# Graph attention kernel: one score product for two heads, one product for the weight sums of four tiles, and the edge types' product moved

### Which function is being tuned?

```python
# first graph network, one of three layers: H = 4 heads of DH = 64
Q = (h @ Wq.T + bq).reshape(-1, H, DH)
K = (h @ Wk.T + bk).reshape(-1, H, DH)
V = (h @ Wv.T + bv).reshape(-1, H, DH)
scores = jnp.einsum('ehd,egd->ehg', Q[src], K[tgt]) / jnp.sqrt(jnp.float32(DH))
attn = jax.nn.softmax(scores, axis=-1)
msg = jnp.einsum('ehg,egd->ehd', attn, V[tgt]).reshape(-1, HID)
msg = msg + Ee[et]                       # three edge types
proj = msg @ Wo.T + bo
m = jax.ops.segment_sum(proj, src, num_segments=n_nodes)
hidden = jax.nn.relu(_layer_norm(hidden + m, ln_g[l], ln_b[l]))
...
# second graph network: per edge and head one weight from a score,
# and per source node the weighted sum of feats[dst] over its edges,
# divided by the sum of the weights
```

### What does the change do?

1. Scores: `q` gets one more axis of two. The queries of the even heads lie in partitions 0 to 63 and those of the odd heads in 64 to 127; each half now has its own 64 columns, and the other half's partitions of those columns are set to zero once, ahead of the layer. One product over 128 partitions with 128 columns replaces two over 64 partitions with 64 columns. ScalarE makes 16 copies of 64 partitions per batch in place of 8 copies of 128. The order of the score banks changes from (e, i) to (i, e), and readers follow it.
2. Edge types: the product of edge embeddings with `Wo` and the addition of `bo` move from the start of the node update to the end of attention, into the PSUM of `kT_ps`.
3. Pooling: the sums of weights of a batch are two products with 128 columns, behind those of all four tiles, in place of eight with 32 columns.

```diff
--- before.py
+++ after.py
@@ -199,7 +199,8 @@
     flat, y = qT[:, 0, :], qT[:, 2, 0:2 * CT * D].rearrange("p (j u d) -> p j u d", j=2, u=CT)
     at = [(H + n) * D for n in range(4)]
     return (flat[:, 0:H * D].rearrange("p (h d) -> p h d", h=H), flat[:, at[0]:at[1]], flat[:, at[1]:at[2]], flat[0:3, at[2]:at[3]],
-            flat[0:DH, at[3]:at[3] + 3 * H].rearrange("p (h n) -> p h n", h=H), qT[0:3, 1, :], y[:, 0], y[:, 1])
+            flat[0:DH, at[3]:at[3] + 3 * H].rearrange("p (h n) -> p h n", h=H), flat[0:3, at[3] + D:at[3] + 2 * D],
+            qT[0:3, 1, :], y[:, 0], y[:, 1])
 
 
 def first_gathers(pool, rows, table, slot_dst, loaded, last_row, batches):
@@ -1100,7 +1101,7 @@
     with ExitStack() as st:
         def s(name, shape, dt=F32):
             return sb("ae_" + name, shape, dt, st)
-        q = s("q", (P, FEW, BT, H, W))
+        q = s("q", (P, FEW, BT, 2, H, W))
         sel = s("sel", (P, FEW, BT, W), BF16)
         kT = s("kT", (P, BT, 2, P))
         own = s("own", (P, 2, H, BT * H))
@@ -1114,15 +1115,15 @@
         kT_ps = pb(st, "kT_ps", (P, BT, 2, P))
         sc_ps = pb(st, "sc_ps", (P, 2, 2, 2, BT * HW))
         out_ps = pb(st, "out_ps", (P, 2, 512))
-        with phase(nc, "ae", "turn", "q_ready", "sel_ready", "kT_ready", "kT_copied",
+        with phase(nc, "ae", "turn", "q_clear", "q_ready", "sel_ready", "kT_ready", "kT_copied",
                    "scores_ready", "own_ready", "top_ready", "low_ready", "exp_ready", "z_ready", "rz_ready",
-                   "att_ready", "weights_ready", "sums_ready", "added", "weights_loaded", ends=(loaded,)) as (block, m):
+                   "att_ready", "weights_ready", "sums_ready", "added", "weights_loaded", "ew_ready", ends=(loaded,)) as (block, m):
 
             @block.sync
             def _(sp):
                 one = bass.ds(layer, 1)
-                wo, gam, bet, bo, ee, types, _, _ = update_parts(qT)
-                sp.wait_ge(m.q_ready, BATCHES * ROW)
+                wo, gam, bet, bo, ee, _, types, _, _ = update_parts(qT)
+                sp.wait_ge(m.q_ready, BATCHES * 2 * ROW)
                 sp.dma_start(ee[:, :, :], t["Ee"][one].rearrange("a p h n -> p (a h) n")).then_inc(m.weights_loaded, 16)
                 sp.dma_start(wo[:, :, :], t["Wo"][one].rearrange("a p h n -> p (a h) n")).then_inc(m.weights_loaded, 16)
                 sp.dma_start(bo[:, :], t["bo"][one].rearrange("a p n -> p (a n)")).then_inc(m.weights_loaded, 16)
@@ -1163,8 +1164,10 @@
                     if after(b, FEW):
                         act.wait_ge(m.scores_ready, b - FEW + 1)
                     for u in range(BT):
-                        act.activation(q[:, k % FEW, u, :, 0:WL], qT[:, :, bass.ds(rows[u], WL)], ACT.Copy).then_inc(m.q_ready, 1)
-                        act.activation(q[:, k % FEW, u, :, WL:W], qT[:, :, bass.ds(rows[BT + u], WH)], ACT.Copy).then_inc(m.q_ready, 1)
+                        for e in range(2):
+                            half = slice(e * DH, (e + 1) * DH)
+                            act.activation(q[half, k % FEW, u, e, :, 0:WL], qT[half, :, bass.ds(rows[u], WL)], ACT.Copy).then_inc(m.q_ready, 1)
+                            act.activation(q[half, k % FEW, u, e, :, WL:W], qT[half, :, bass.ds(rows[BT + u], WH)], ACT.Copy).then_inc(m.q_ready, 1)
 
                 def step(b, n, k):
                     if not isinstance(b, int) or b + 1 < BATCHES:
@@ -1207,7 +1210,7 @@
                     if new:
                         v.wait_ge(m.scores_ready, b + 1)
                         v.tensor_reduce(own[:, j, :, :].rearrange("p g x -> p (g x)"),
-                                        sc_ps[:, j, :, :, :].rearrange("p e i (x w) -> p (e i x) w", w=W),
+                                        sc_ps[:, j, :, :, :].rearrange("p i e (x w) -> p (i e x) w", w=W),
                                         axis=AX.X, op=ALU.max).then_inc(m.own_ready, 1)
                     if old:
                         v.wait_ge(m.exp_ready, b)
@@ -1241,12 +1244,17 @@
                                             bc(att[:, jo, 2 * f:2 * f + 2, :, :].rearrange("p u g h -> p u (g h)"), 3, W),
                                             bc(sel[:, ko % FEW, 2 * f:2 * f + 2, :], 2, GH), ALU.mult).then_inc(m.weights_ready, 1)
 
+                for e in range(2):
+                    v.memset(q[(1 - e) * DH:(2 - e) * DH, :, :, e, :, :], 0.0).then_inc(m.q_clear, 1)
                 batches(v, 0, BATCHES, SETS, step)
                 step(BATCHES, None, BATCHES % SETS)
                 for b in (BATCHES - 2, BATCHES - 1):
                     rows = tile_rows(nc, mybir.EngineType.DVE, tile_row, b)
                     for n in range(ROW):
                         add(b, b % SETS, rows, n)
+                _, _, _, bo, _, ew, _, _, _ = update_parts(qT)
+                v.wait_ge(m.ew_ready, 1)
+                v.tensor_tensor(ew, kT_ps[0:3, 0, :, :].rearrange("p i n -> p (i n)"), bo, ALU.add)
 
             @block.tensor
             def _(pe):
@@ -1261,20 +1269,18 @@
                 def scores(b, n, k):
                     if after(b, 2):
                         pe.wait_ge(m.own_ready, b - 1)
-                    for e in range(2):
-                        for i in range(2):
-                            pe.matmul(sc_ps[:, k % 2, e, i, :], ident_big[:, :], bc(marks[:, bass.ds(b * BT, BT), :], 2, H),
-                                      start=i == 0, stop=False)
-                    pe.wait_ge(m.q_ready, b * ROW + ROW)
+                    for i in range(2):
+                        for e in range(2):
+                            pe.matmul(sc_ps[:, k % 2, i, e, :], ident_big[:, :], bc(marks[:, bass.ds(b * BT, BT), :], 2, H),
+                                      start=e == 0, stop=False)
+                    pe.wait_ge(m.q_ready, b * (2 * ROW) + 2 * ROW)
                     for u in range(BT):
                         if u % 2 == 0:
                             pe.wait_ge(m.kT_copied, b * 2 + (u // 2 + 1))
                         for i in range(2):
-                            for e in range(2):
-                                rows = slice(e * DH, (e + 1) * DH)
-                                last = pe.matmul(sc_ps[:, k % 2, e, i, u * HW:(u + 1) * HW], kT[rows, u, i, :],
-                                                 q[rows, k % FEW, u, :, :].rearrange("p h w -> p (h w)"),
-                                                 start=False, stop=u == BT - 1 and i == 1)
+                            last = pe.matmul(sc_ps[:, k % 2, i, :, u * HW:(u + 1) * HW], kT[:, u, i, :],
+                                             q[:, k % FEW, u, :, :, :].rearrange("p e h w -> p e (h w)"),
+                                             start=False, stop=u == BT - 1)
                     last.then_inc(m.scores_ready, 1)
 
                 def sums(b, n, k):
@@ -1284,9 +1290,9 @@
                         o = out_ps[:, k % 2, u * HW:(u + 1) * HW]
                         for i in range(2):
                             for e in range(2):
-                                head, at = 2 * i + e, 2 * e + i
+                                head = 2 * i + e
                                 last = pe.matmul(o[e * DH:(e + 1) * DH, :], kv[:, k, u, D + head * DH:D + (head + 1) * DH],
-                                                 wgt[:, k % 2, u, at * H:(at + 1) * H, :].rearrange("p h w -> p (h w)"),
+                                                 wgt[:, k % 2, u, head * H:(head + 1) * H, :].rearrange("p h w -> p (h w)"),
                                                  start=i == 0, stop=i == 1)
                     last.then_inc(m.sums_ready, 1)
 
@@ -1298,23 +1304,28 @@
                         sums(b - 2, None, (k - 2) % SETS)
 
                 transposes(0, 0, 0)
+                pe.wait_ge(m.q_clear, 2)
                 batches(pe, 0, BATCHES - 1, 3, step)
                 step(BATCHES - 1, (BATCHES - 1) // SETS, (BATCHES - 1) % SETS)
                 for b in (BATCHES - 2, BATCHES - 1):
                     sums(b, None, b % SETS)
+                wo, _, _, _, ee, _, _, _, _ = update_parts(qT)
+                pe.wait_ge(m.weights_loaded, 96)
+                for h in range(H):
+                    last = pe.matmul(kT_ps[0:3, 0, :, :].rearrange("p i n -> p (i n)"), ee[:, h, :], wo[0:DH, h, :], start=h == 0, stop=h == H - 1)
+                last.then_inc(m.ew_ready, 1)
 
 
 def node_update(nc, t, sb, pb, g):
 
     hid, eps, totals = g["hid"], g["eps"], g["totals"]
-    wo, gam, bet, bo, ee, types, y, yn = update_parts(g["qT"])
+    wo, gam, bet, _, _, ew, types, y, yn = update_parts(g["qT"])
     with ExitStack() as st:
         def s(name, shape, dt=F32):
             return sb("nu_" + name, shape, dt, st)
-        ew = s("ew", (3, D))
         stats, mv, std, rstd = ln_buffers(s)
-        ew_ps, prod = pb(st, "ew_ps", (P, 512)), pb(st, "nu_prod", (P, 3, 512))
-        with phase(nc, "nu", "ew_ready", "ew_done", "hid_back", "used", "added+dve", "turn",
```

(16 more changed lines are left out.)

### What does the profiler show before the change?

The page is one execution under the profiler, slowest core; times in us unless marked ns, Lnnn a source line. Parts: engine busy times, 40 slices in busy tenths (PEclk is TensorE's granted clock), DMA queues, the critical chain, the costliest instruction groups (busy, mean ns, idle before and its releaser), DMA issues. The chain is left out here.

```text
span 4953.8 us, 110710 instructions
## 1 busy us (share of the span) xinstructions
PE 3502.2 (71%) x36105; PEld 2735.9 (55%) x36105; DVE 2734.0 (55%) x8902; ACT 1429.5 (29%) x5904; POOL 2421.5 (49%) x2373
## 2 busy tenths in 40 slices
PE   3666553778877787788777877778785646666677
PEld 3444342466766646666665566666563535555666
DVE  7666666366666545666665466666542424444523
ACT  0222220233333214333331333333222212222122
POOL 2666656455555325555550455555203466666201
PEclk9999855898899898989998899999987755555589
DMA  1110002445555314555550355555214633333100
GB/s 60 44 39 27 1 1 69 147 138 150 145 151 152 108 65 135 150 149 150 152 149 34 122 153 150 151 153 149 69 33 160 129 80 86 86 86 86 29 27 21
DMA packets 209056, 493.69 MB, mean 100 GB/s; under 512 B 73145, under 2 KB 97301, under 8 KB 207880
## 3 DMA queue, kind: packets, MB, share of 16 engines
q0 software_dynamic: 149120, 429.71, 31.5%
q1 hardware_dynamic: 59799, 62.33, 4.1%
HBM read 430.59 MB, written 62.94 MB: 100 GB/s over the span
## 5 line engine op out<-in xcount | busy, mean ns | idle before, releaser
L1142 POOL DMA_INDIRECT kv<-kv_table,slot_dst x1200 | 1218.2, 1015 | 926.0 <-PE out_ps L1288 626.4
L1288 PE MATMUL out_ps<-hid,kv 128*64 128x64 f32 x9984 | 545.1, 239 | 442.4 <-issue 407.5
L1288 PEld LDWEIGHTS out_ps<-hid,kv 128*64 128x64 f32 x9984 | 428.0, 148 | 585.4 <-issue 538.6
L1209 DVE TENSOR_REDUCE ae_own<-sc_ps 128x64 f32<-128x1024 f32 x312 | 381.9, 1224 | 633.6 <-DMA nodes_placed<-rows,node_pos 581.8
L1275 PE MATMUL sc_ps<-ae_q,ae_kT 64*128 64x64 f32 x9984 | 683.2, 291 | 18.5 <-ACT ae_kT L1151 18.5
L1275 PEld LDWEIGHTS sc_ps<-ae_q,ae_kT 64*128 64x128 f32 x9984 | 638.7, 204 | 91.8 <-ACT ae_kT L1151 49.3
L741 POOL DMA_INDIRECT edge_records<-rec_c,idx x416 | 424.4, 1020 | 362.2 <-ACT rec_c L501 237.3
L1193 DVE TENSOR_TENSOR totals<-totals,out_ps 128x32 f32 x2496 | 445.8, 179 | 209.9 <-DVE totals L1193 3.4
L1151 ACT ACTIVATE ae_kT<-kT_ps 128x512 f32<-128x512 f32 x624 | 340.9, 594 | 712.0 <-remote 589.9
L1890 POOL DMA_INDIRECT kv<-feature_table,slot_dst x412 | 420.9, 1022 | 219.4 <-DMA kv<-kv_table,slot_dst 117.5
L2009 PE MATMUL pe_out<-pe_wgt,kv 128*64 128x16 f32 x3328 | 275.3, 269 | 193.1 <-issue 126.0
(11 more groups left out here) (444 smaller groups left out, 5654.7 us busy)
## 6 DMA issues: line engine op xcount, KB each, us to landing
kv<-kv_table,slot_dst POOLq DMA_INDIRECT x1248
et_w<-in_EW SPq DMA_DIRECT2D x56, 192.5 KB
expert_in<-kv SPq DMA_DIRECT2D x14, 512.0 KB
et_xs<-expert_in SPq DMA_DIRECT2D x56, 128.0 KB, 3.7
expert_out<-et_o POOLq DMA_DIRECT2D x56, 128.0 KB, 3.7
edge_records<-rec_c,idx POOLq DMA_INDIRECT x416
kv<-feature_table,slot_dst POOLq DMA_INDIRECT x416
nodes_placed<-kv SPq DMA_DIRECT2D x12, 512.0 KB
```

Of the source, the lines that this page charges most:

```text
L1142: pool.indirect_dma_start(kv[:, b % SETS, u, :], None, kv_d, bass.IndirectOffsetOnAxis(ap=slot_dst[:, b * BT + u:b * BT + u + 1], axis=0), ...
L1209: v.tensor_reduce(own[:, j, :, :].rearrange("p g x -> p (g x)"), sc_ps[:, j, :, :, :].rearrange("p e i (x w) -> p (e i x) w", w=W), axis=A ...
L1288: last = pe.matmul(o[e * DH:(e + 1) * DH, :], kv[:, k, u, D + head * DH:D + (head + 1) * DH], wgt[:, k % 2, u, at * H:(at + 1) * H, :].rea ...
```

### What were the times without the change?

| | |
|---|---|
| time before, median of 3 runs | 4951.7 us (4951.08 to 4953.25) |
| profiled execution, its own time | 4955.7 us |
| its span | 4953.8 us |
| TensorE matmuls busy | 3502.2 us, 71% of the span, 36105 records |
| TensorE weight loads busy | 2735.9 us, 55% |
| VectorE busy | 2734.0 us, 55%, 8902 instructions |
| GpSimd busy | 2421.5 us, 49%, 2373 instructions |
| ScalarE busy | 1429.5 us, 29%, 5904 instructions |
| granted TensorE clock, mean | 0.829 of full speed |

### Did it help?

New time over old: 0.963, so faster.

The changed kernel takes 4761.0 us (median of 8 runs, 4758.2 to 4777.1) against 4949.4 us of 8 runs of the kernel before: a ratio of 0.963, interval 0.9615 to 0.9643, so 188 us less. The profiled execution took 4760 us, its span is 4758.1 us.

What follows compares the result with a forecast made beforehand. TensorE was taken to bound the attention layers. 4951.7 us less 125 (scores), 5 (pooling) and 9 (edge types) gave about 4813 us, put at 4830 us as part of the gap may have other causes; range 4650 to 4985.

Steps and rivals of the forecast that it cites:

- GpSimd is held back by the sums, a batch takes 7.1 us against 4 x 1.0 us for its gathers, TensorE bounds it: Attention: GpSimd waits once per batch for TensorE's sums; about 7.1 us per batch against 4 x 1.0 us for gathers.
- Sixteen records of 128 columns take as long as 32 of 64, 2.0 us: Attention scores: time follows columns, row halves seem not to overlap, so 16 records of 128 columns again take 2.0 us.
- Fewer records shrink the gap in the sums by 125 us: Attention sums: 32 fewer of about 152 instructions shrink the 1.1 us gap by a third to a half, 125 us.
- ScalarE's eight copies more hide: Attention: eight more ScalarE copies, up to 1.7 us per batch, hide in the kT copy's idle time, 2.4 us each.
- Pooling 5 us, edge types 9 us: Pooling's ones products lose 12 of 16 records per batch, 5 us; moving the edge types' product saves together 9 us.
- The strongest way to the other side, side by side halves that a full product loses: Attention: if halves ran partly side by side, full products cost 0.5 us more per batch, about 5090 us; slower 0.20.
- the sum, 4813 us: Whole kernel: 4951.7 us less 125, 5 and 9 us for scores, pooling and edge types, about 4813 us.
- the likeliest case, 4830: Whole kernel: 4830 us, set above the sum as part of the gap may be something other than late instructions.

### Why was the prediction right in its direction and 69 us short?

The forecast was 4830 us (4650 to 4985), faster at 0.7; 4761 us was measured.

The main cause: in attention GpSimd issues four gathers per batch of 512 edge slots, which take it about 5 us, and while it does so TensorE is held some 50 records into its batch (the first gap in the sums, the products of weights and values, comes at record 51 before and 50 after; from there on only a few records at a time get through) and its signals reach the others late. What TensorE still has to do afterwards stands between one batch's gathers and the next. The change takes 16 of 76 records out ahead of that point, so 5 records of the sums are left behind the signal of the transposed keys in place of 15. GpSimd idles a median 1.41 us between batches in place of 1.97: 0.31 us of that from the fewer records behind that signal, and 0.26 us because the signal itself came earlier after the last gather, 0.76 us in place of 1.02; the four gathers took 0.14 us longer, so a batch is 0.42 us shorter. GpSimd's wait for the sums fell from 626.4 to 431.8 us in all. The gathers are shown to be part of it: with them left out, the kernel before took 4330.5 us and the changed one 4316.2, at 4.95 and 4.94 us per batch. So is the number of products: with 16 one-column products added to the changed kernel it took 4861.2 us, and with each score product cut in two again, over all 128 partitions, 4904.7 us.

- *GpSimd is held back by the sums, a batch takes 7.1 us against 4 x 1.0 us for its gathers, TensorE bounds it.* The wait is right and is the row that moved. The gathers cost more than that: 4.91 us from the start of the first to the end of the fourth, with 0.3 us between two. That TensorE by itself bounds the batch is wrong: without gathers the same products fit in 4.95 us, and VectorE bounds.
- *Sixteen records of 128 columns take as long as 32 of 64, 2.0 us.* Right (1.93 us before, 1.79 after), by luck, as the reason was wrong. I took it that time follows columns and that the two row halves do not overlap. With two products of 64 columns over all 128 partitions, 32 records took 3.52 us: 110 ns for a record. So before the change the two halves of a pair did run side by side: in the trace the two start 3 to 7 ns apart, and the pairs about 112 ns apart. A full record of 128 columns takes 112 ns as well. The Trainium skill, "TensorE: Matmul & The Clock Gate", section "LDWEIGHTS (loading the stationary operand)", says that a weight load takes the columns of the weights over 1.2, in ns, whatever the rows; for 128 that gives an estimate of 107 ns, and the 110 to 112 ns measured here agree.
- *Fewer records shrink the gap in the sums by 125 us.* This is the step that failed, and the term that was too small: 125 us for the scores' part, which measured 158 us. That the gap shrinks by a third to a half had no working behind it, as 32 instructions fewer of 152 are a fifth. The idle time for "issue" ahead of the sums' products did fall by 132 us (407.5 to 275.2), so the size of the term came out near by luck, but that time is a sign of the hold and no cost of its own: in the kernel with two products per pair it fell to 157.7 us while the time rose by 144. And the instructions were not late: without gathers the same ones ran with no idle time put down to "issue". What counts is the time between two batches' gathers, 0.56 us less at the median. The median batch is 0.42 us shorter, which gives 131 us in 312 batches. Another 27 us of the attention's gain lie in stretches at the clock's lower level (1.2 GHz), which the forecast did not consider: the 58 batches that touched one took 7.37 us on average before, against 6.86 for the others, and 76 such batches took 6.48 against 6.45 after.
- *ScalarE's eight copies more hide.* Right as far as the traces show: the copies of queries rose from 540 to 1098 us busy, 1.8 us per batch, the idle time ahead of the copy of kT fell from 712 to 300, and the time still fell. Their cost alone was not measured.
- *Pooling 5 us, edge types 9 us.* 9 and 14 us by the run with the scores' change alone, the second as the difference of two profiles; with the gathers left out of both kernels the attention stages differed by only 7 us with that product included. In pooling GpSimd's gathers were busy 421 us of 659 before, with 96 us between them and only 118 us of other waits ahead of them, so there was little to gain; this is read from the trace and was not tested.
- *The strongest way to the other side, side by side halves that a full product loses.* The halves did overlap, but a full record is no slower than a pair.

Of the 69 us, 33 are the scores' term, 4 the pooling and 5 the edge types; 17 are the step from the sum, 4813 us, to the likeliest case, 4830, which was taken for gaps of other causes; and some 10 are left in stages that the change does not touch.

Why the gathers hold TensorE and its signals is not settled. These runs show that they do, and that plain loads of the same 1 MB per batch issued by SyncE do not (4305.3 us). That it is the issuing on GpSimd and not the gathered transfers as such is the likeliest reading; no run here parts the two. The Trainium skill, "DMA: Bandwidth & Descriptors", section "SWDGE vs HWDGE vs iDMA", says that GpSimd writes the descriptors of such transfers itself and that those of the hardware path never touch that way; the run with plain loads agrees in that it lost the hold, but it does not show that the writing of descriptors is to blame, nor which step of it.

### What carries over to other kernels?

Where GpSimd issues gathers most of the time, look at what stands between the last gather of a batch and the first of the next, and shorten that. Busy time of another engine that falls inside the issuing can be nearly free: with each score product cut in two, the scores took 1.7 us more per batch than before the change, at the same number of records, and the batch took 6.88 us in both. "issue" idle on TensorE is not proof of late instructions: leave out the suspected neighbour once and see whether the gap goes. Before merging or splitting products, read the time of one record at two widths: here 32 bit records with 128 weight columns took the same 110 to 112 ns with 64 and with 128 moving columns, so cutting one in two doubled its time.

### What did the runs show of the hardware that was not expected?

- While GpSimd issued gathers, signals of finished products came late: a median 3.6 us for the scores before, 1.9 us after, 0.014 to 0.024 us without gathers. The transposes' signal came 0.5 to 1.05 us behind the last gather of a batch in eight of ten cases of the two kernels together.
- Where the hold sets in goes by the number of records more than by time: the first gap in the sums comes at record 51 before, 50 after and 53 with each score product over 128 partitions cut in two, though the scores take 1.93, 1.79 and 3.52 us in the three. With 16 one-column records added it comes at record 57.
- A 32 bit record with 128 weight columns took 110 to 112 ns with 64 moving columns, and as much with 128, at the upper level of the clock (2.4 GHz); at the lower (1.2 GHz) records with 128 columns came 213 ns apart. Two records over different halves of the partitions took 112 ns together.
- Plain loads of the same size, issued by SyncE, ran at 212 GB/s beside the full pipeline, gathers at 144 to 154 GB/s; both rates are those that the pace of the batches asked for, and not a limit of the memory.
